# A selective-scan mixer and a mixture of experts on one NeuronCore: both phases in one program block, shared weights split during the last scan pass, four shared slabs beside the last routing, eight tile buffers

## The chip, the cores and the metric

The kernel runs on one core of a Trainium2 chip. The metric is device time in microseconds (us). Engines are named as in the profile: PE is TensorE's matmul, PEld its weight load, DVE is VectorE, ACT is ScalarE, POOL is GpSimd, SP is SyncE, which here issues DMAs only. PEclk is the granted clock of TensorE as a share of 2.4 GHz.

## The reference

The input is u, 4 sequences of 1024 tokens with 256 channels, float32. Two pre-norm blocks with residuals follow each other:

```python
x = u
x = x + mixer(layernorm(x))       # in_proj 256 -> 1288; causal conv of 4 taps; silu; softplus(dt);
                                  # states of 8 heads x 64 x 128, carried from chunk to chunk;
                                  # y = (y_diag + y_off + D * x) * silu(z); rms norm; out_proj 512 -> 256
xf = layernorm(x)                 # second block
y = swiglu(xf, sw1, sw2, sw3)     # shared: 256 -> 352 -> 256, silu(x @ w1) * (x @ w3) @ w2
weights, indices = top_k(softmax(xf @ gate_w), 2)
for e in range(8):                # routed: 256 -> 176 -> 256, each token with two of eight experts
    y = y + cw[:, e:e + 1] * swiglu(xf, rw1[e], rw2[e], rw3[e])
x = x + y
```

## The kernel before

The 4096 tokens are NS = 8 slabs of TOK = 512, each of CH = 4 chunks of 128. A float32 product is made of three float32r matmuls of high and low parts (`product`, L97 to L99), so each operand is first split: ScalarE copies the high part, VectorE subtracts it for the low part.

**Phase one**, `mixer` (L400), and **phase two**, `experts` (L1219), each open a program block of their own (`nc.Block()`); between them all engines meet. Every engine has its own program, whose order is written out by hand as a string of pieces. The digit behind a letter is a chunk or a block, and `+` means the next slab.

- Pieces of the mixer: X transposes the normalised tokens, L their statistics and N their norm, Z projects gate and dt, B projects and convolves one of six channel blocks (I its edge from the slab before), D turns dt into decay exponents, G their running sum, E chunk sums, S decay matrices, V a copy of the sum, A transposes of a chunk, Y states and outputs of a chunk with the gating by silu(z), W the skip D * x, T transposes of y, O the out-projection and the residual sum x_kept. C is ScalarE's share of E.
- Pieces of class `Routing` (L113), which do the second layernorm and the choice of experts for the slab before: P statistics, Q norm, M transposes, K gate logits, R softmax, top two and the slots in the sorted table (groups `ROUTED` = slabs (0,1), (2,3), (4,5), (6), (7)), U the scatter of the token rows into the table, four indirect DMAs of POOL per slab and choice (U0, U1; L368).

```python
        def run(eng, name, piece):
            step(piece, FRONT, -1, 1, NS)
            step(piece, " ".join(x for x in ORDER[name].split() if x.endswith("+")), -1, 1, NS)
            for s in range(NS):
                step(piece, ORDER[name], s // 2, s % 2, NS - 1 - s)
```

Phase two has three stages. In the first, `GAP`, three shared slabs (EARLY = 3, in the order `SHARED` = 6, 0, 1, 2, 3, 4, 5, 7) run on PE beside the weight splits, the routing of slab 7 and the tables of the sorted rows. H00 is the hidden layer of shared slab 0, block 0 (L97 to L99), D00 its down projection, S silu, G the gated product and its high part, L its low part, F adds the result to x, X splits the slab's tokens, W0 splits the shared weights and W1 to W4 the experts' (L1710), T makes the tables, C (POOL) the tables' constants, N counts rows. SP loads the weights, tokens and x of the slabs, writes nine blocks of blank rows (L1463) and waits for all scatters.

The second stage is a loop over TILES = 71 tiles of 128 sorted rows, in software pipeline: `tile_x` transposes the rows (L1543), `tile_f`, `tile_g`, `tile_d` do hidden, gate and down, VectorE scales the result (`tile_out`, L1798), POOL scatters it to a row per token and choice (L1840). POOL also copies each row's destination and weight (`read_rows`, L1834, L1835). Rows and outputs have four buffers each (`t % 4`), and a load needs its fourth predecessor's transposes and copies.

The third stage, `TAIL`, has the other five shared slabs and, as C on VectorE (`combine`, L1807), two additions of 1024 columns per slab of the scattered results; `store_out` stores a slab at a time.

## Time and profile before

| What | Value |
|---|---|
| Median of 3 runs | 823.84 us (821.97 to 825.31) |
| The profiled execution | 823.86 us, its span 821.8 us |
| PE busy, share of the span | 710.2 us, 86% (4102 matmuls) |
| PEld | 600.8 us, 73% |
| DVE | 564.1 us, 69% (1157 instructions) |
| ACT | 401.7 us, 49% |
| POOL | 424.9 us, 52% |
| Mean granted clock of PE | 0.93 |
| Moved by DMA | 69.41 MB, mean 84 GB/s |

Busy time of an engine is an average over stages that have different limits. The span falls into the mixer (to 490 us), the change of blocks and the first splits (to 506.2), three shared slabs beside the last routing (to 556.4), the tiles (to 732.3), five shared slabs and the end. What an edit is worth is read in its stage, at the wait that ends last there.

### The profile page before, as it was taken

The numbers are of one execution on the slowest core, as the hardware profiler recorded it, in microseconds if no ns is written. First come the engines' busy times: TensorE is split into PE (matmuls) and PEld (weight loads), VectorE is DVE, ScalarE is ACT, GpSimd is POOL, SyncE is SP. The second block draws the span as 40 slices with busy tenths as digits, with TensorE's granted clock in tenths as the row PEclk, the third lists the DMA queues.
The fourth block names the chain that finished last, engine by engine and source line by source line (L and its number), as shares of the span: only waits on it lengthen the run. The fifth ranks groups of instructions, "written<-read, shape, count | busy, mean of one in ns | idle before, by whom it ended". The sixth has DMA issues, their size and how long they took to land. (4 is left out here: it accounts for less than half of the span.)

```text
span 821.8 us, 14072 instructions
## 1 busy us (share of the span) xinstructions
PE 710.2 (86%) x4102; PEld 600.8 (73%) x4102; DVE 564.1 (69%) x1157; ACT 401.7 (49%) x892; POOL 424.9 (52%) x790
## 2 busy tenths in 40 slices
...
DMA packets 39656, 69.41 MB, mean 84 GB/s; under 512 B 5405, under 2 KB 29342, under 8 KB 39328
## 3 DMA queue, kind: packets, MB, share of 16 engines
...
## 5 line engine op out<-in xcount | busy, mean ns | idle before, releaser
L1840 POOL DMA_INDIRECT picked_outputs<-stage,dest x71 | 70.0, 985 | 84.9 <-DVE stage L1798 80.2
L994 DVE SCALAR_TENSOR_TENSOR acc<-bank,vecs,acc 128x509 f32<-128x509 f32 x144 | 106.7, 746 | 9.9 <-ACT acc L888 6.2
L802 PEld LDWEIGHTS bank<-xdt,mix 128*128 128x128 f32 x512 | 65.0, 199 | 17.3 <-issue 17.0
L368 POOL DMA_INDIRECT sorted_tokens<-xn,slot x64 | 65.5, 1024 | 19.3 <-issue 14.6
L1675 ACT ACTIVATE sv<-ebank 128x176 f32<-128x176 f32 x71 | 22.5, 317 | 96.4 <-PE ebank L1565 96.4
L97 PE MATMUL ebank<-xt_h,ws_l 128*128 128x512 f32 x96 | 42.0, 437 | 30.3 <-DVE ws_l L1710 18.2
L817 PE MATMUL bank<-wo_n,yt 128*128 128x256 f32 x256 | 62.9, 390 | 2.1 <-ACT yt L902 2.1
L802 PE MATMUL bank<-xdt,mix 128*128 128x128 f32 (+1 forms) x512 | 62.9, 278 | 0.0
L1177 POOL TENSOR_TENSOR y<-y,xd 128x512 f32<-128x512 f32 x32 | 43.9, 1372 | 33.4 <-DVE y L1036 33.4
L817 PEld LDWEIGHTS bank<-wo_n,yt 128*128 128x128 f32 x256 | 47.0, 193 | 8.4 <-ACT yt L902 2.8
L1785 DVE TENSOR_TENSOR sv<-ebank,sv 128x176 f32<-128x176 f32 x71 | 24.2, 341 | 40.9 <-ACT sv L1675 39.8
L1798 DVE TENSOR_SCALAR stage<-ebank,weight 128x256 f32<-128x256 f32 x71 | 34.3, 483 | 25.0 <-PE ebank L1593 20.0
L1563 PE MATMUL ebank<-wr_l,g_h 128*128 x142 | 48.5, 342 | 0.0
L867 ACT ACTIVATE decay<-bank 128x512 f32<-128x512 f32 x64 | 35.4, 600 | 26.6 <-PE bank L736 26.6
L1564 PE MATMUL ebank<-wr_h,g_l 128*128 x142 | 47.8, 337 | 0.0
L1565 PE MATMUL ebank<-wr_h,g_h 128*128 x142 | 47.8, 337 | 0.0
L1591 PE MATMUL ebank<-wr_l,g_h 88*128 x142 | 46.9, 330 | 0.2 <-issue 0.2
L97 PEld LDWEIGHTS ebank<-xt_h,ws_l 128*128 128x128 f32 x96 | 19.8, 207 | 36.8 <-issue 26.7
L888 ACT ACTIVATE acc<-bank,vecs 128x512 f32<-128x512 f32 x48 | 37.1, 772 | 15.7 <-PE bank L99 15.6
L97 PE MATMUL bank<-win_h,xnt_l 128*128 128x260 f32 x128 | 41.3, 323 | 3.7 <-ACT sz L872 2.2
L97 PE MATMUL bank<-xnt_h,win_l 128*128 128x512 f32 x96 | 43.0, 448 | 1.7 <-DVE acc L994 1.7
L1162 POOL TENSOR_TENSOR xcd<-xdt,decay 128x512 f32<-128x512 f32 x32 | 34.9, 1092 | 14.2 <-DVE xdt L1010 7.3
...
## 6 DMA issues: line engine op xcount, KB each, us to landing
...
```

Source lines behind the costliest of these rows:

```text
L97: nc.tensor.matmul(out, ll, rh, start=first, stop=False)
L368: G.indirect_dma_start(self.xs_d, bass.IndirectOffsetOnAxis(self.slot[:, j, at:at + 1], 0), self.xn[:, b, c, :], None).then_inc(self.scatt ...
L802: last = nc.tensor.matmul(bank[5][:, cols], mix[:, j % 2, h, :], xdt[:, j % 2, cols], start=True, stop=True)
L817: last = nc.tensor.matmul(bank[7][:, 0:DM], yt[:, j % 2, b, :], wo_n[:, b, :], start=b == 0, stop=b == KI - 1)
L888: sig(A(acc[:, g, :], bank[g][:, :], ACT.Identity, bias=vecs[:, V_BIAS + j:V_BIAS + j + 1], scale=vecs[:, tap:tap + 1]), acc_ready)
L994: sig(V.scalar_tensor_tensor(acc[:, g, late:], bank[g][:, 0:TOK - late], vecs[:, tap:tap + 1], acc[:, g, late:], ALU.mult, ALU.add), conv_ ...
L1177: sig(G.tensor_tensor(y[:, j % 2, :], y[:, j % 2, :], xd[:, j % 2, :], ALU.add), y_skip)
L1563: nc.tensor.matmul(out, xh, wr_l[:, :, :, at], start=k == 0, stop=False)
L1564: nc.tensor.matmul(out, xl, wr_h[:, :, :, at], start=False, stop=False)
L1565: last = nc.tensor.matmul(out, xh, wr_h[:, :, :, at], start=False, stop=k == KD - 1)
L1591: nc.tensor.matmul(out, gh, wr2_l[0:FH, h, at], start=h == 0, stop=False)
L1840: G.indirect_dma_start(y_d, bass.IndirectOffsetOnAxis(dest[:, t:t + 1], 0), yo[:, t % 4, :], None, bounds_check=2 * PICK - 1, oob_is_err=F ...
```

## The change

- One program block holds both phases. `build` opens it and hands it to both. Each engine's phase two begins with a wait for the last x_kept, and PE's also for the routing of slab 6.
- The orders of the mixer are now three tables per engine: `FRONT` (opening), `BODY` (seven passes) and `LAST`. In the opening PE does B2 and B3 ahead of G0, and ScalarE's Exp work stands together.
- `LAST` has pieces H: the high and low parts of the three shared weights and of slab 6's tokens on ScalarE and VectorE, and the tables' constants on POOL. The split weights lie in the memory of the in-projection's split weights. U1 of slab 5 goes to `GAP`.
- EARLY = 4: a fourth shared slab stands in `GAP`. H of the fifth one's block 0 is inside the tile loop, at its last tile.
- Tile buffers are DEEP = 8, POOL reads destinations six tiles ahead, x and tokens of later slabs are loaded during the tiles, and the split tokens have a second pair of buffers (`xts`).
- In the tail POOL adds the routed results of the last four slabs (C4 to C7) before VectorE's F, VectorE those of the first four behind it. The last four slabs are stored in halves.

```diff
+        self.wide_h = sb("wide_h", [P, KD, WIN], F32R)
+        self.wide_l = sb("wide_l", [P, KD, WIN], F32R)
+        self.xnt_h = sb("xnt_h", [P, KD, TOK], F32R)
+        self.xnt_l = sb("xnt_l", [P, KD, TOK], F32R)
...
+    def scalar_split(self, act, j):
+
+        A = self.nc.scalar.activation
+        need(act, self.z_ps, self.NS - 1, 2 * CH)
+        need(act, self.b_ps, self.NS - 1, NB)
+        if j < 3:
+            if j == 0:
+                act.wait_ge(self.raw_in.handle, 48)
+            hi, _, src = self.shared_weights(j)
+            sig(A(hi, src, ACT.Copy), self.wh_ready)
...
-        ORDER = {
-            "PE": "B3 Y2 M0 B4 G0 O0 A3 T1 K0 B5 Y3 S0 A0+ O1 E0 S1 T2 X0+ O2 R1 A1+ S2 T3 Y0+ S3 A2+ Z0+ "
-                   "O3 Z1+ Z2+ Z3+ T0+ B0+ B1+ Y1+ B2+",
-            "ACT": "Z1 Z2 Z3 D0 B0 B1 T0 B2 Q0 B3 G0 M0 O0 B4 A3 T1 B5 N0 C0 R0 S0 A0+ O1 E0 T2 X0+ S1 A1+ "
-                   "O2 S2 T3 S3 A2+ Z0+ O3",
-            "DVE": "L0 A2 T0 P0 D0 N0 B0 B1 Y1 Q0 B2 Y2 B3 G0 T1 A3 K0 B4 B5 R0 Y3 T2 A0+ R1 X0+ T3 R2 A1+ "
-                   "Y0+",
-            "POOL": "Y1 A2 I1 P0 Y2 D0 I2 T0 W1 I3 V0 T1 A3 I4 W2 Y3 I5 W3 O0 O1 Y0+ B0+ T2 A0+ U0 T3 W0+ L0+ "
-                   "O2 O3 A1+ U1 I0+",
+        FRONT = {
+            "PE": "X0 Z0 Z1 Z2 Z3 B0 B1 B2 B3 G0 B4 E0 B5 A0+ S0 S1 S2 X0+ S3 Y0+ Z0+ A1+ Z1+ A2+",
+            "ACT": "X0 Z0 Z1 Z2 Z3 D0 B0 B1 B2 G0 B3 B4 N0 B5 C0 E0 A0+ S0 S1 S2 S3 X0+ Z0+ A1+ Z1+ Z2+ A2+ "
+                   "Z3+ D0+",
+            "DVE": "X0 L0 D0 B0 B1 B2 N0 B3 G0 B4 B5 L0+ A0+ X0+ Y0+ A1+ N0+",
+            "POOL": "L0 I0 B0 B1 I1 I2 D0 B2 I3 I4 V0 Y0+ A0+ B0+ B3 W0+ B4 A1+ I5 L0+ B5",
         }
-        FRONT = "X0 L0 Z0 Z1 N0 Z2 Z3 D0 B0 I0 B1 I1 G0 V0 B2 I2 B3 I3 B4 I4 B5 I5 S0 E0 S1 C0 S2 S3"
+        BODY = {
+            "PE": "Z2 Z3 B0 Y1 B1 T0 M0 B2 Y2 O0 B3 G0 A3 K0 T1 B4 O1 B5 Y3 S0 T2 E0 A0+ O2 S1 R1 S2 X0+ S3 "
+                   "Y0+ A1+ T3 Z0+ O3 Z1+ A2+",
+            "ACT": "B0 Q0 B1 M0 T0 B2 G0 B3 A3 O0 T1 B4 B5 N0 O1 C0 R0 T2 S0 A0+ S1 E0 S2 X0+ O2 S3 T3 A1+ "
+                   "Z0+ O3 Z1+ Z2+ A2+ Z3+ D0+",
+            "DVE": "P0 T0 A2 D0 Q0 B0 Y1 B1 Y2 B2 T1 G0 B3 K0 A3 B4 T2 B5 R0 Y3 R1 A0+ R2 X0+ L0+ T3 Y0+ A1+ "
+                   "N0+",
+            "POOL": "P0 Y1 I0 A2 Y2 D0 I1 W1 T0 I2 W2 T1 I3 V0 A3 I4 O0 Y3 I5 B0+ W3 O1 T2 A0+ Y0+ U0 L0+ T3 "
+                   "O2 A1+ O3 W0+ U1",
+        }
+        LAST = {
+            "PE": "Y1 T0 O0 Y2 M0 A3 T1 O1 K0 Y3 T2 O2 T3 O3 R1",
+            "ACT": "H0 H1 T0 Q0 O0 M0 T1 A3 H2 O1 T2 H3 R0 O2 T3 O3",
+            "DVE": "P0 H0 A2 T0 Q0 Y1 T1 Y2 H1 A3 K0 T2 R0 Y3 T3 H2 R1 H3 R2",
+            "POOL": "A2 P0 Y1 T0 Y2 O0 W1 U0 T1 A3 U1 Y3 W2 H0 W3 T2 O1 O2 T3 O3",
+        }
...
+                    if kind == "U" and j and m == NS - 3:
+                        continue
...
-            step(piece, FRONT, -1, 1, NS)
-            step(piece, " ".join(x for x in ORDER[name].split() if x.endswith("+")), -1, 1, NS)
-            for s in range(NS):
-                step(piece, ORDER[name], s // 2, s % 2, NS - 1 - s)
-
-        block = ctx.enter_context(nc.Block())
+            step(piece, FRONT[name], -1, 1, NS)
+            for s in range(NS - 1):
+                step(piece, BODY[name], s // 2, s % 2, NS - 1 - s)
+            step(piece, LAST[name], (NS - 1) // 2, 1, 0)
...
-        EARLY = 3
+        EARLY = 4
+        LATER_LOADS = {16 + 8 * k: EARLY + k for k in range(3) if EARLY + k < NS - 1}
+        Y_ORDER = [4, 5, 0, 6, 1, 7, 2, 3]
         SHARED = [6, 0, 1, 2, 3, 4, 5, 7]
         assert NS == 8 and sorted(SHARED) == list(range(NS))
         GAP = {
-            "PE": "H00 H01 H02 M D00 K D01 H10 H11 R H12 D02 H20 D10 N D11 H21 D12 H22 D20 D21 D22",
-            "ACT": "X0 W0 Q W1 S00 S01 G00 W2 M G01 X1 S02 R G02 S10 W3 S11 W4 X2 G10 S12 G11 S20 G12 "
-                   "S21 G20 S22 G21 G22",
-            "DVE": "P X0 Q W0 W1 G00 L00 G01 W2 L01 K R0 G02 X1 R1 G10 L02 W3 R2 G11 X2 F0 G12 L10 L11 "
-                   "W4 G20 L12 T F1 L20 G21 G22 L21 L22 F2",
-            "POOL": "P C U60 U61 U70 U71",
+            "PE": "H00 H01 H02 D00 H10 H11 D01 H12 D02 M K H20 D10 D11 H21 H22 R N D12 H30 H31 D20 H32 D21 "
+                   "D22 D30 D31 D32",
+            "ACT": "S00 W1 G00 S01 X1 G01 S02 W2 S10 Q G02 S11 S12 G10 X2 M G11 S20 R G12 S21 W3 X3 G20 W4 "
+                   "S22 S30 G21 S31 G22 G30 G31 S32 X4 G32",
+            "DVE": "P G00 L00 G01 X1 G02 Q L01 G10 L02 W1 X2 G11 F0 L10 L11 K R0 G12 W2 G20 R1 L12 W3 R2 X3 "
+                   "G21 G22 L20 F1 G30 W4 L21 T L22 G31 L30 F2 G32 L31 L32 X4 F3",
+            "POOL": "P U51 U60 U70 U61 U71",
         }
         TAIL = {
-            "PE": "H30 H31 D30 H32 H40 D31 D32 H41 H42 D40 D41 H50 D42 H51 H52 H60 D50 H61 D51 D52 H62 "
-                   "D60 H70 D61 D62 H71 H72 D70 D71 D72",
-            "ACT": "X3 S30 S31 G30 S32 X4 G31 S40 G32 G40 S41 S42 G41 G42 X5 S50 S51 G50 S52 X6 G51 S60 "
-                   "G52 S61 G60 S62 X7 G61 G62 S70 S71 G70 S72 G71 G72",
-            "DVE": "X3 G30 L30 C0 X4 G31 G32 L31 L32 G40 L40 G41 F3 C1 G42 L41 L42 C2 X5 G50 G51 X6 G52 "
-                   "F4 L50 L51 L52 C3 G60 F5 L60 G61 X7 G62 L61 L62 C4 C5 G70 F6 G71 L70 L71 G72 L72 C6 "
-                   "F7 C7",
+            "PE": "H41 H42 H50 D40 D41 H51 D42 H52 H60 D50 D51 H61 D52 H62 H70 D60 H71 D61 D62 H72 D70 D71 "
+                   "D72",
+            "ACT": "S40 S41 G40 X5 X6 S42 G41 G42 S50 G50 S51 S52 G51 X7 S60 G52 G60 S61 S62 G61 S70 G62 S71 "
+                   "G70 S72 G71 G72",
+            "DVE": "G40 L40 X5 G41 L41 G42 L42 G50 X6 G51 F4 L50 G52 L51 C0 X7 G60 L52 C1 G61 F5 G62 L60 L61 "
+                   "G70 C2 L62 G71 C3 F6 L70 L71 G72 L72 F7",
+            "POOL": "C4 C5 C6 C7",
...
+        def turn(i, j):
+
+            return (i * SB + j + EARLY + 1) % 2
+
+        def xts(i):
+
+            if i < EARLY or (i - EARLY) % 2 == 0:
+                return xt_h, xt_l
+            return [flat3(w)[:, 4 * CH * DM:4 * CH * DM + KD * TOK].rearrange("p (k n) -> p k n", k=KD)
+                    for w in (wr_h, wr_l)]
...
             def load_tile(t):
-                if t >= 4:
-                    need(sp, t_x_ps, t - 4, 1)
-                    need(sp, dest_ready, t - 4, 2)
+                if t >= DEEP:
+                    need(sp, t_x_ps, t - DEEP, 1)
+                    need(sp, dest_ready, t - DEEP, 2)
                 row = sp.value_load(tab[t:t + 1, 0:1], min_val=0, max_val=ROWS - P)
-                sp.dma_start(xs[:, t % 4, :], xs_d[bass.ds(row, P), :]).then_inc(xs_in[t % 4].handle, 16)
+                sp.dma_start(xs[:, t % DEEP, :], xs_d[bass.ds(row, P), :]).then_inc(rows_in[t % DEEP].handle, 16)
...
             conv_done(sp, 0)
-            load_raw(0)
             load_raw(1)
-            load_x1(0)
+            load_raw(2)
             load_x1(1)
+            load_x1(2)
             load_weights(3)
             load_weights(4)
-            load_raw(2)
-            load_x1(2)
+            for i in range(3, EARLY + 1):
+                load_raw(i)
+                if i < EARLY:
+                    load_x1(i)
...
-            for t in range(4):
+            for t in range(TILES):
                 load_tile(t)
-            for t in range(4, TILES):
-                load_tile(t)
-                if t in (16, 24, 32):
-                    load_x1(t // 8 + 1)
-                if t == 40:
-                    load_raw(3)
-            for k in range(4):
-                sp.wait_ge(yo_stored[k].handle, 16 * ((TILES - 1 - k) // 4 + 1))
-            for i in range(NS):
+                if t in LATER_LOADS:
+                    load_x1(LATER_LOADS[t])
+                    if LATER_LOADS[t] > EARLY:
+                        load_raw(LATER_LOADS[t])
+            for k in range(DEEP):
+                sp.wait_ge(yo_stored[k].handle, 16 * ((TILES - 1 - k) // DEEP + 1))
+            for i in Y_ORDER:
                 load_y(i)
-            load_raw(4)
-            load_raw(5)
-            for i in range(NS):
-                store_out(i)
-            need(sp, stored, NS - 1, 16)
+            for i in range(EARLY + 3, NS - 1):
+                load_x1(i)
+                load_raw(i)
...
+            need(pe, r.x1_ready, NS - 1, CH)
+            need(pe, r.route, len(ROUTED) - 2, r.R_SLOT)
...
+                if t == TILES - 1:
+                    hidden(EARLY, 0)
...
+                if i >= EARLY:
+                    need(dve, combined, i - EARLY, 2)
+                elif m < NS - 2:
...
+            for t in range(6):
                 read_rows(t)
             for t in range(TILES):
-                if t + 2 < TILES:
-                    read_rows(t + 2)
+                if t + 6 < TILES:
+                    read_rows(t + 6)
                 scatter_tile(t)
+
+            play(TAIL["POOL"], {"C": combine})
...
+        block = ctx.enter_context(nc.Block())
```

ScalarE at the opening of the mixer, before: L840 is the silu of a conv block (xs), L888 the copy of its projection with the first tap (acc), L867 the exponentials of S (decay), L862 those of E.

```order
L888 ACTIVATE acc<-bank,vecs 128x512
L840 ACTIVATE xs<-acc 128x512
L867 ACT_TABLE_LOAD
L867 ACTIVATE decay<-bank 128x512 x2
L862 ACTIVATE ecs<-bank 128x64
L867 ACTIVATE decay<-bank 128x512 x2
L840 ACT_TABLE_LOAD
L840 ACTIVATE xs<-acc 128x512
L867 ACT_TABLE_LOAD
L867 ACTIVATE decay<-bank 128x512 x4
```

The same place now (xs is L937, acc L988, decay L967):

```order
L930 ACTIVATE xn<-u_ln,nb,rstd 128x256 x4
L986 ACTIVATE halo<-bank 128x3
L988 ACTIVATE acc<-bank,vecs 128x512
L937 ACTIVATE xs<-acc 128x512 x2
L962 ACT_TABLE_LOAD
L962 ACTIVATE ecs<-bank 128x64
L996 ACTIVATE bt<-bank 128x128
L967 ACTIVATE decay<-bank 128x512 x8
```

All Silu work of the first slab now stands ahead of one table load, and all Exp work behind it; two switches between them are gone.

VectorE in the mixer's last pass, before. L1039 gates the last chunk of y, L321 to L340 are the end of the routing of slab 6 (its R1 and R2).

```order
L321 TENSOR_TENSOR both<-pick 128x32
L324 TENSOR_REDUCE added<-both 128x8
L327 TENSOR_TENSOR seen<-seen,added 128x8
L1039 TENSOR_TENSOR y<-y,sz 128x512
L333 TENSOR_TENSOR place<-bank,base 128x32
L336 TENSOR_TENSOR placed<-pick,place 128x32 x2
L338 TENSOR_REDUCE slot_f<-placed 128x4 x2
L340 TENSOR_SCALAR slot<-slot_f 128x4 x2
```

Now (the gating is L1142, R1 begins at L366, and L240 is the low part of the third shared weight):

```order
L1128 TENSOR_TENSOR y<-bank,ecs 128x512
L1134 MEMSET st 128x512
L1139 TENSOR_TENSOR y<-y,bank 128x512
L1142 TENSOR_TENSOR y<-y,sz 128x512
L240 TENSOR_TENSOR wide_l<-ws_raw,wide_h 128x768
L366 TENSOR_REDUCE total<-shifted 128x4
L367 RECIPROCAL inv<-total 128x4
L368 TENSOR_TENSOR score<-shifted,inv 128x32
```

The gating of the last chunk has moved from behind R1 to ahead of it, and a split of 768 columns stands between them.

POOL at the hand-over, before. L403 and L1828 are the ends of one block's program and the start of the next, L368 the scatters.

```order
L1184 TENSOR_TENSOR rms<-mse,neg_half 128x1
L362 TENSOR_SCALAR xn<-row_of 128x4
L364 COPY xn<-cw 128x4
L368 DMA sorted_tokens<-xn,slot 33920x260 x4
L1181 TENSOR_SCALAR mse<-ssq 128x1
L1184 TENSOR_TENSOR rms<-mse,neg_half 128x1
L1193 TENSOR_TENSOR x_kept<-mixed,u_res 128x256 x2
L362 TENSOR_SCALAR xn<-row_of 128x4
L364 COPY xn<-cw 128x4
L368 DMA sorted_tokens<-xn,slot 33920x260 x4
L403 UNCONDITIONAL_BRANCH
L1828 UNCONDITIONAL_BRANCH
```

Now (x_kept is L1299, the scatters L421; the tables' constants, of which L474 to L480 are the last, stand ahead):

```order
L1283 TENSOR_TENSOR y<-y,xd 128x512
L1287 TENSOR_SCALAR mse<-ssq 128x1
L1290 TENSOR_TENSOR rms<-mse,neg_half 128x1
L1299 TENSOR_TENSOR x_kept<-mixed,u_res 128x256 x2
L1287 TENSOR_SCALAR mse<-ssq 128x1
L1290 TENSOR_TENSOR rms<-mse,neg_half 128x1
L1299 TENSOR_TENSOR x_kept<-mixed,u_res 128x256
L1939 UNCONDITIONAL_BRANCH
L405 TENSOR_SCALAR ve<-mv 128x4
L407 TENSOR_TENSOR rstd<-ve,neg_half 128x4
L415 TENSOR_SCALAR xn<-row_of 128x4
L417 COPY xn<-cw 128x4
```

The scatters of slab 5's and 6's rows no longer stand between the last chunks' x_kept; the constants do their work earlier, and one group of four scatters more comes behind the hand-over.

## Rows read from the trace of the kernel before

**Rows 1.** Windows of the span: PE, PEld, DVE, ACT, POOL busy us (instructions), PEclk, DMA, GB/s

```profile
106.00:430.00 324.00, 310.49 (x1815) 258.98 (x1814) 265.17 (x510) 209.38 (x453) 224.87 (x366) 0.96 0.16 55
430.00:490.00 60.00, 47.51 (x221) 35.41 (x219) 35.12 (x85) 17.08 (x40) 38.00 (x53) 0.83 0.08 27
490.00:506.20 16.20, 0.00 (x0) 0.00 (x1) 5.67 (x14) 6.00 (x10) 8.75 (x21) 0.55 0.44 165
506.20:556.40 50.20, 45.13 (x246) 38.74 (x246) 36.88 (x77) 26.07 (x34) 22.19 (x27) 0.94 0.57 176
556.40:732.30 175.90, 166.59 (x1136) 154.55 (x1136) 107.65 (x283) 66.54 (x215) 89.63 (x211) 0.97 0.37 114
732.30:822.00 89.70, 70.05 (x361) 58.81 (x360) 51.16 (x67) 22.05 (x38) 2.00 (x3) 0.93 0.41 153
```

**Rows 2.** Timeline, opening: start us, us, engine line op out<-in [idle before <-releaser]

```profile
35.00 0.80 PE L720 MATMUL bank<-causal,a_f 128*128 128x128 f32 x2 [5.94 <-POOL a_f L1110]
...
39.33 2.32 DVE L994 SCALAR_TENSOR_TENSOR acc<-bank,vecs,acc 128x509 f32<-128x509 f32 x3 [2.08 <-ACT acc L888]
...
52.06 1.28 ACT L840 ACT_TABLE_LOAD   x1
```

**Rows 3.** Waits of PE, 106 to 430 us: total us, times, longest

```profile
PE bank L809 <- DVE y L1039: 4.6, 6, 1.2
```

**Rows 4.** Timeline, the mixer's last pass

```profile
476.83 1.65 POOL L1177 TENSOR_TENSOR y<-y,xd 128x512 f32<-128x512 f32 x1 [3.64 <-DVE y L1036]
477.27 0.18 DVE L313 TENSOR_REDUCE total<-shifted 128x4 f32<-128x32 f32 x1
...
482.38 0.69 DVE L1039 TENSOR_TENSOR y<-y,sz 128x512 f32<-128x512 f32 x1
...
488.69 0.72 POOL L1193 TENSOR_TENSOR x_kept<-mixed,u_res 128x256 f32<-128x256 f32 x1 [0.55 <-ACT mixed L907]
```

**Rows 5.** Timeline of PE, last shared slab, at full clock

```profile
738.03 0.39 PE L98 MATMUL ebank<-xt_l,ws_h 128*128 128x512 f32 x1
738.26 0.40 PE L99 MATMUL ebank<-xt_h,ws_h 128*128 128x512 f32 x1
...
813.69 0.28 PE L98 MATMUL ebank<-ws_l,g_h 128*128 128x256 f32 x1
813.81 0.28 PE L99 MATMUL ebank<-ws_h,g_h 128*128 128x256 f32 x1
```

**Rows 6.** Timeline of VectorE, SyncE and GpSimd beside the last routing

```profile
515.77 3.16 DVE L1710 TENSOR_TENSOR wr_l<-stage,wr_h 128x1408 fp32r<-128x1408 f32 x2
...
524.13 0.35 SPq L1427 DMA_DIRECT2D ws_raw<-normalised_between  x1
...
543.39 8.55 SPq L1463 DMA_DIRECT2D sorted_tokens<-blank  x8
...
545.91 0.97 POOL L368 DMA_INDIRECT sorted_tokens<-xn,slot  x1 [0.31 <-issue]
```

**Rows 7.** Timeline of VectorE and GpSimd in the expert tiles

```profile
640.84 0.48 DVE L1798 TENSOR_SCALAR stage<-ebank,weight 128x256 f32<-128x256 f32 x1 [0.15 <-PE ebank L1593]
...
642.99 0.48 DVE L1798 TENSOR_SCALAR stage<-ebank,weight 128x256 f32<-128x256 f32 x1
...
729.44 0.98 POOL L1840 DMA_INDIRECT picked_outputs<-stage,dest  x1 [0.66 <-POOL weight L1835]
...
731.38 0.98 POOL L1840 DMA_INDIRECT picked_outputs<-stage,dest  x1 [0.64 <-POOL weight L1835]
```

**Rows 8.** Waits of PE, 555 to 732 us: total us, times, longest

```profile
PE ebank L1543 <- DMA stage<-sorted_tokens: 10.5, 18, 2.5
```

**Rows 9.** Timeline of PE and VectorE, last shared slabs

```profile
781.19 0.47 PE L97 MATMUL ebank<-xt_h,ws_l 128*128 128x512 f32 x1 [2.15 <-ACT xt_h L1641]
...
815.97 2.48 DVE L1807 TENSOR_TENSOR x_kept<-x_kept,wr_h 128x1024 f32<-128x1024 f32 x2
```

**Rows 10.** Tile y on GpSimd: ns min/median/max, first to last us

```profile
L1177 POOL TENSOR_TENSOR y<-y,xd x32: 1257/1280/1655, 71.8 to 476.8; 128x512 f32<-128x512 f32 x32
```

More of the change, by code:

```diff
@@ L1229, in experts @@
         TILES = 2 * NS * CH + E - 1
+        DEEP = 8
         PICK, ROWS, REG, xs_d = r.PICK, r.ROWS, r.REG, r.xs_d
@@ L1874, in _, with combine @@
-            play(GAP["POOL"], {"P": lambda: r.pool_piece(pool, "P", 0, NS - 1), "C": constants,
-                               "U": lambda m, j: r.pool_piece(pool, "U", j, m)})
-            for t in range(2):
+                    .then_inc(yo_stored[t % DEEP].handle, 16)
+            def combine(i):
+                m = SHARED[i]
+                if m < NS - 2:
+                    pool.wait_ge(x1_in[m].handle, 16)
+                else:
+                    need(pool, r.xn_ready, m, CH)
+                pool.wait_ge(rows_in[i].handle, y_loaded(i))
+                for k in range(2):
+                    if k:
+                        need(pool, combined, i - EARLY, 1)
+                    sig(G.tensor_tensor(flat(x1[m]), flat(x1[m]), flat(yb[i][:, k]), ALU.add), combined)
```

271 lines of the change are left out of this document (149 added, 122 removed).

## The prediction

> **What bounds the kernel now.** I read the windows by stage first [rows 1]. In the mixer's steady part, 106 to 430 us, TensorE (PE) is busy 310.5 of 324 us at a mean granted clock of 0.96 of 2.4 GHz: six passes of 54 us, bound by PE. At 430 the picture changes. The last pass has no next slab to project, PE is busy 47.5 of 60 us at 0.83, and between 490 and 506.2 it does nothing: that is the change of program blocks, the split of the shared weights, and PE's wait for it. Three shared slabs follow to 556.4, then 71 expert tiles in 175.9 us, then five shared slabs and the end in 89.7 us. So the time lies on PE's path all through, and the question for each edit is how much of PE's idle and half-speed time it removes. PE's own work hardly changes.
>
> **Opening of the mixer.** PE waits 5.9 us for a_f, standing at G0 ahead of the third conv block; VectorE's conv chain for that block, which sets the first A0, starts at 39.33 only [rows 2]. The new order puts B2 and B3 ahead of G0. The two earlier blocks leave VectorE at 33.5 (39.33 less 2.1 us idle, and by the same timeline 1.1 us of cum copies and 2.6 us of waiting for cum), so 5.8 us become free, less the copies that come back: 4.7. ScalarE also loads its Exp table once where it switched Exp, Silu, Exp: two loads of 1.28 us [rows 2], on the path because A0 needs the last Silu. Together 7.3; I take **-7** (from -4 to -10).
>
> **Steady passes.** The tables give the same pieces in nearly the same order. The long chain of the routing (R1) now comes before A0 on VectorE, beside PE's decay matmuls; before, PE waited 4.6 us at the transposes of y, its largest entry in the list of waits [rows 3]. All its idle time there is 13.5 us [rows 1], and the clock (0.96) costs at most another 13. I take **-3**. The bounds are -15 and, as nothing excludes a worse fit of POOL's scatters, +8.
>
> **Last pass and hand-over.** The last gate of y waited on VectorE behind R1, from 477.27 to 482.38, and POOL's four scatters stood ahead of the last x_kept, done at 489.4 [rows 4]. Now T3 stands before R1, the scatters go earlier, four more go into the next phase, and three weight splits and the tile constants are added. By the rows: y with its skip at 478.5, gate 479.4, transposes to x_kept some 5.4 us more, 485. PE's first shared matmul waits besides for R1 (5.1), one split of ws (about 1), the slab's own split (1.3) and R2 (1.5), all on VectorE after 479.4: about **488.7 in place of 506.2**, 17.5 us earlier. The splits cost nothing else: PE idles 12.5 us in that pass [rows 1].
>
> **Four slabs beside the last routing.** One slab is 36 matmuls of 512 columns, one each 0.23 us, and 36 of 256, one each 0.12 [rows 5]: 12.7 us. Four are 51. Routing on PE adds 4, half speed at the start about 3 (0.94 over 50.2 us in the same stage now), waits 3. That would end at 549.5. But it won't: the fourth slab's tokens are a new late thing. SP sends them behind the second half of the down weights, which waits for the second wide split (W2, 3.16 us on VectorE). From that split's end to the next slab's load is now 5.2 us (518.9 to 524.13) [rows 6]. In the new order W2 follows routing step R0, that follows nine pieces of PE (21 us): W2 ends near 522.4, the load is issued at 527.6, lands 4.9 later, is split by 535, where PE is ready at 531. Tables follow H30 and a split, near 542.5; then eight padding stores, 8.55 us on SP, as now from 543.39. POOL's 20 scatters (16 now) at 0.97 + 0.31 us [rows 6] end near 551 with their landing. So tiles start where they start now: **0** (from -4 to +6), with **one slab more done**. The whole 17.5 us is spent here.
>
> **Tiles.** Of 71 tiles, PE waits 18 times for a tile's rows, 10.5 us by its own count [rows 8]; and each wait also delays what follows. Tiles without such a wait come every 2.15 us (640.84 to 642.99 [rows 7]), while the mean is 2.43 (175.9 us less 9.1 for the first tile and 6.2 for the last four by the timeline, over 66). With eight buffers a load may be issued eight tiles ahead, 17 us against 2.1 us of transfer. The next limits are close, but lower: POOL's shortest step from scatter to scatter is 1.94 us (729.44 to 731.38), and VectorE is busy 107.7 us over 71 tiles, 1.52 each [rows 1]. First and last tiles as now, 66 at 2.155: 157.5. The first piece of the next slab (12 matmuls, 2.8 us) is put inside. I add 1.7 for leftover waits: 162 against 175.9, **-14** (from -6 to -15.5).
>
> **Tail.** Five slabs now take 81.8 us from the last tile matmul to the last down matmul (814.1 [rows 5]), 16.4 each. Their work is 12.7; the rest is waits for the token split (2.15 us each, three times near it [rows 9]) and the half clock after each (0.93 over the stage). In the change a second pair of buffers lets the split run one slab ahead, its tokens are loaded during the tiles, and PE doesn't pause at the stage's start. Four slabs less the piece already done: 48.0, plus 5 for waits: 53. **-29** (from -20 to -33). The additions of routed results for the last four slabs move to POOL: by its rate for such an add, 1.28 us per 512 columns, 5.1 us a slab, 20 in all, done before the last down matmul.
> After the last matmul there are now 7.7 us: two additions, two more of 1.24 for the routed part [rows 9], the store. The last two go and the store is halved: **-3**.
>
> **Sum:** -7 - 3 + 0 - 14 - 29 - 3 = -56. The profiled execution took 823.9 us (span 821.8), the median of the runs is 823.8, so both give the same: **768 us**.
>
> **Rivals.**
> 1. *The tiles don't speed up.* Loads four deep are late because POOL reads a tile's destination only after an older scatter; the chain of waits runs through exactly that. Against it: eight deep, this read is six tiles ahead. If something else holds tiles at 2.43 (POOL at 1.94 leaves little), 175.9 + 2.8 instead of 162: **785**.
> 2. *The tail is held by the adds.* POOL's adds and VectorE's run together for the first time on these tiles. POOL's add of two SBUF tiles took 1257 ns alone and up to 1655 beside VectorE [rows 10]. With 0.4 us more on the 20 VectorE operations of the tail that read SBUF twice, all on the path, 8 us more: **776**. The Trainium skill, GPSIMD Engine Reference, Specifications, says that GpSimd shares its SBUF interfaces with VectorE and contends with VectorE instructions that have two SBUF inputs. By that rule this rival would be the outcome; VectorE is busy only 51 of 90 us there [rows 1], so most of it should be covered.
> 3. *The start of the tiles slips*, by the late fourth slab, or by a table or scatter that VectorE's fuller queue delays: 6 us, **774**.
> 4. *The mixer gains all its idle time*, -15 in place of -3: **756**.
> 5. *Slower.* A fixed order is as good as its worst wait. If POOL's scatters (two groups of four, 5.1 us each, on an engine busy 225 of 324 us [rows 1]) now stand ahead of the rstd or the state decay that PE needs next, each pass lengthens by up to one group's 5.1 plus what PE loses at half clock. It decides from 8 us a pass, as seven passes then cost the 56; with 9 it gives **831**. In the trace only one such wait (5.1 us, last pass) shows, in the same order of pieces: unlikely.
> That the change doesn't do what it says: a load that still waits for its fourth predecessor is excluded by the code, eight buffers and eight semaphores.
>
> **How the numbers follow.** Forecast 0.50, rival 1 0.08, rival 2 0.14, rival 3 0.12, rival 4 0.13, rival 5 0.02, a small net gain by several misses 0.01. The forecast's own terms give 748 to 785 by their bounds, hardly all at once. With rivals 1 to 4 and two of them together (798): **748 to 798**. A measurement tells 0.5% from no change: faster 0.97, same 0.01, slower 0.02.
>
> **What would show it.** Right: no PE gap between the mixer's last matmul and the first shared one beyond 5 us; a first shared matmul near 479 (488.7 less 10); expert tiles every 2.15 us with no idle for sorted_tokens; four slabs in the tail at 13 to 14 us each, the clock near 1.00. Wrong: passes of the mixer at 54 us or more; tiles at 2.3 or more with idle time on POOL; PE waiting at the down matmuls of the tail for VectorE, while POOL adds.

## The result, and the profile after

The changed kernel takes **786.0 us** (median of 4 runs, 784.4 to 786.9) where the kernel before took 824.6 on the same chip: a ratio of 0.953, 95% interval 0.949 to 0.957. The forecast was 768, its range 748 to 798. The gain is 38.6 us, not 56.

| Stage | before, us | after, us | measured | forecast |
|---|---|---|---|---|
| To the last x_kept of slab 0 | 125.8 | 112.5 | -13.3 | -7 |
| Six passes, to slab 6's last x_kept | 322.4 | 338.5 | **+16.1** | **-3** |
| To PE's first shared matmul | 58.1 | 40.7 | -17.3 | -17.5 |
| Shared slabs in the gap, to the first tile | 50.2 | 70.0 | +19.7 | +17.5 |
| Tiles, to PE's last tile matmul | 175.6 | 159.2 | -16.4 | -14 |
| Tail, to the last down matmul | 81.8 | 57.4 | -24.4 | -29 |
| End | 8.0 | 4.4 | -3.6 | -3 |
| Span | 821.8 | 782.6 | -39.2 | -56 |

(Each border is the start of the instruction named, in the timelines; x_kept is GpSimd's last for the slab. The row of the passes, 19 us off, alone holds more than the whole error.)

First the changed kernel's windows, with the columns of [rows 1], cut at these borders (the last two at the instruction's end); below them the six passes before, cut alike:

```profile
112.50:451.00 338.50, 315.19 (x1775) 259.15 (x1773) 257.15 (x514) 201.35 (x440) 225.75 (x365) 0.94 0.15 53
451.00:491.70 40.70, 27.68 (x142) 20.84 (x142) 25.27 (x60) 12.58 (x28) 31.70 (x55) 0.92 0.09 29
491.70:561.70 70.00, 58.89 (x319) 50.22 (x319) 46.40 (x98) 33.59 (x48) 26.98 (x32) 0.94 0.57 171
561.70:721.20 159.50, 158.63 (x1149) 153.84 (x1150) 107.41 (x284) 62.80 (x214) 89.79 (x211) 0.98 0.43 129
721.20:778.50 57.30, 49.85 (x276) 43.11 (x274) 44.86 (x45) 16.52 (x29) 24.71 (x10) 0.94 0.56 211
```

```profile
125.80:448.20 322.40, 305.48 (x1766) 253.34 (x1764) 263.50 (x514) 201.76 (x437) 224.91 (x366) 0.96 0.16 55
```

In the six passes PE's idle time grew from 16.9 to 23.3 us, and the busy time of the same matmuls from 305.5 to 315.2 at a lower clock (0.94, was 0.96): of the 16.1 us, 6.4 are idle time and 9.7 clock. The tiles are almost without idle time. PE's waits from 110 to 430 us tell what is new in the passes (columns as in [rows 3]):

```profile
PE bank L269 <- DVE cum_s L1107: 11.3, 6, 2.1
PE bank L259 <- ACT xn L296: 3.8, 12, 1.1
PE bank L914 <- ACT yt L1002: 1.9, 2, 0.9
```

L269 is K0, the gate logits of the routing. It waits once in each pass for VectorE's low part of cum. The wait did not exist before. Here is one of the six in the timeline, PE and then VectorE:

```profile
243.90 0.40 PE L817 MATMUL bank<-causal,a_f 128*128 128x128 f32 x2
...
244.47 0.60 PE L873 MATMUL bank<-ident,xs 128*128 128x128 f32 x4
247.00 1.92 PE L269 MATMUL bank<-gate_w,xt 128*128 128x8 f32 x16 [1.93 <-DVE cum_s L1107]
...
245.14 0.69 DVE L1142 TENSOR_TENSOR y<-y,sz 128x512 f32<-128x512 f32 x1 [1.24 <-POOL y L1283]
245.75 0.21 DVE L1106 COPY cum_q<-cum 32x128 f32<-32x128 f32 x1
...
246.56 0.30 DVE L1107 TENSOR_TENSOR cum_s<-bank,cum 32x128 f32<-32x128 f32 x1
```

G0 (L817) writes the running sum into bank 6; VectorE must copy it out (L1106, L1107) before K0 may write there. The old table had O0, A3 and T1 between G0 and K0 on PE. The new one has A3 alone, and on VectorE the gating T1 (L1142), itself waiting for GpSimd, stands ahead of the copies. K0 itself is 16 matmuls of 8 columns. And the clock falls after the wait:

```profile
244.00:248.00 4.00, 2.07 (x20) 1.86 (x18) 2.70 (x7) 2.78 (x8) 3.75 (x5) 1.00 0.00 0
248.00:252.00 4.00, 4.00 (x22) 3.39 (x22) 3.59 (x6) 1.19 (x3) 3.92 (x5) 0.76 0.02 4
252.00:256.00 4.00, 4.00 (x15) 3.16 (x14) 2.84 (x4) 1.11 (x4) 2.28 (x4) 0.81 0.00 0
256.00:260.00 4.00, 4.00 (x25) 3.06 (x25) 3.34 (x6) 4.00 (x9) 1.01 (x5) 1.00 0.00 0
```

At the start of the tiles, PE waits 5.4 us for the first rows. GpSimd's and SyncE's rows there:

```profile
534.46 0.72 POOL L415 TENSOR_SCALAR xn<-row_of 128x4 f32<-128x4 f32 x1 [27.38 <-DVE slot L393]
...
553.78 0.96 POOL L421 DMA_INDIRECT sorted_tokens<-xn,slot  x1 [0.30 <-issue]
...
544.71 9.24 SPq L1570 DMA_DIRECT2D sorted_tokens<-blank  x8
559.57 3.70 SPq L1542 DMA_DIRECT2D stage<-sorted_tokens  x4
...
561.69 0.69 PE L1650 MATMUL ebank<-ident,stage 128*128 128x128 f32 x2 [5.36 <-DMA stage<-sorted_tokens]
```

GpSimd idles 27 us for slab 7's slots, though slab 6's second group (U61) needs none of them: it stands behind U70. The last scatter lands 4.9 us after its issue, at 558.7, and it is for this landing that SyncE waits ahead of the first load of rows (waits of SyncE, 555 to 562 us: total us, times, longest); the padding stores have landed by 555.6:

```profile
SPq L1574 <- DMA sorted_tokens<-xn,slot: 4.7, 1, 4.7
```

Last, the tail. VectorE, GpSimd and PE beside the late additions (L1965 and L1917 add routed results, L1824 splits tokens, L1868 gates, L1872 makes a low part):

```profile
729.69 10.85 POOL L1965 TENSOR_TENSOR x_in<-x_in,wr_l 128x1024 f32<-128x1024 f32 x4 [6.19 <-DMA wr_l<-picked_outputs]
746.11 6.63 POOL L1965 TENSOR_TENSOR x_kept<-x_kept,wr_h 128x1024 f32<-128x1024 f32 x2
...
733.17 5.09 DVE L1824 TENSOR_TENSOR xnt_l<-ws_raw,xnt_h 128x512 fp32r<-128x512 f32 x2
738.18 0.68 DVE L1868 TENSOR_TENSOR sv<-ebank,sv 128x512 f32<-128x512 f32 x1
...
743.83 6.72 DVE L1917 TENSOR_TENSOR x_kept<-x_kept,stage 128x1024 f32<-128x1024 f32 x2
750.47 3.42 DVE L1824 TENSOR_TENSOR wr_l<-xt,wr_h 128x512 fp32r<-128x512 f32 x2
753.82 0.68 DVE L1868 TENSOR_TENSOR sv<-ebank,sv 128x512 f32<-128x512 f32 x1
...
755.24 0.55 PE L97 MATMUL ebank<-wide_h,g_l 128*128 128x256 f32 x1 [6.74 <-ACT g_h L1766]
```

Two splits take 5.09 us instead of 1.29 (those of 724.3 us, ahead of GpSimd's additions), two additions 6.72 instead of 2.48 [rows 9], while the gating, one of whose inputs is in PSUM, keeps its 0.68. The gating of the seventh slab stands behind them, and PE waits for it.

### The profile page after: what moved, and what is told of

It is laid out like the page before. It is cut to its first block, busy times and chain, and to the rows that moved or that the text cites. A ratio compares the mean times of both kernels' runs of the same rounds, so it can differ in the third digit from the quotient of the medians.

```text
span 782.6 us, 14072 instructions
## 1 busy us (share of the span) xinstructions
PE 697.4 (89%) x4102; PEld 597.8 (76%) x4102; DVE 556.8 (71%) x1149; ACT 392.6 (50%) x890; POOL 449.0 (57%) x798
## 4 chain that ended last, share of the span: by engine, by line
PE 58%; POOL 15%; DVE 10%; issue 6%; ACT 5%; DMA 3%; SPq 0%; DVEq 0%; POOLq 0%; ACTq 0%
POOL sorted_tokens L421 5%; PE bank L914 5%; PE bank L899 4%; PE bank L97 3%; PE bank L99 3%; PE ebank L1670 3%; PE bank L98 3%; PE ebank L1672 3%; PE ebank L1671 3%; PE ebank L97 2%; PE ebank L98 2%; PE ebank L99 2%; PE ebank L1698 2%; DVE acc L1097 2%; PE bank L269 2%
## 5 line engine op out<-in xcount | busy, mean ns | idle before, releaser
L1097 DVE SCALAR_TENSOR_TENSOR acc<-bank,vecs,acc 128x509 f32<-128x509 f32 x144 | 107.6, 748 | 22.9 <-ACT acc L988 19.2
L421 POOL DMA_INDIRECT sorted_tokens<-xn,slot x64 | 64.9, 1015 | 19.2 <-issue 14.3
L899 PEld LDWEIGHTS bank<-xdt,mix 128*128 128x128 f32 x512 | 62.9, 193 | 15.9 <-issue 15.9
L914 PE MATMUL bank<-wo_n,yt 128*128 128x256 f32 x256 | 68.0, 413 | 6.3 <-ACT yt L1002 6.3
L914 PEld LDWEIGHTS bank<-wo_n,yt 128*128 128x128 f32 x256 | 52.4, 212 | 16.2 <-ACT yt L1002 7.2
L899 PE MATMUL bank<-xdt,mix 128*128 128x128 f32 (+1 forms) x512 | 61.2, 273 | 0.0
L1283 POOL TENSOR_TENSOR y<-y,xd 128x512 f32<-128x512 f32 x32 | 41.1, 1285 | 25.3 <-DVE y L1139 25.1
L97 PE MATMUL bank<-xnt_h,wide_l 128*128 128x512 f32 x96 | 47.4, 494 | 3.8 <-DVE acc L1097 3.8
L988 ACT ACTIVATE acc<-bank,vecs 128x512 f32<-128x512 f32 x48 | 37.2, 775 | 22.5 <-PE bank L99 22.5
L97 PE MATMUL bank<-wide_h,xnt_l 128*128 128x260 f32 x128 | 41.2, 322 | 2.6 <-DVE xnt_l L1082 1.5
L967 ACT ACTIVATE decay<-bank 128x512 f32<-128x512 f32 x64 | 35.2, 600 | 14.8 <-PE bank L833 14.8
L98 PE MATMUL bank<-xnt_l,wide_h 128*128 128x512 f32 x96 | 42.0, 437 | 0.0
L99 PE MATMUL bank<-xnt_h,wide_h 128*128 128x512 f32 x96 | 41.8, 435 | 0.0
L1120 DVE TENSOR_TENSOR mix<-decay,bank 128x1024 f32<-128x1024 f32 x32 | 38.8, 1214 | 3.5 <-ACT bt L996 2.5
```

What stands on the lines that cost most here:

```text
L97: nc.tensor.matmul(out, ll, rh, start=first, stop=False)
L98: nc.tensor.matmul(out, lh, rl, start=False, stop=False)
L99: return nc.tensor.matmul(out, lh, rh, start=False, stop=last)
L421: G.indirect_dma_start(self.xs_d, bass.IndirectOffsetOnAxis(self.slot[:, j, at:at + 1], 0), self.xn[:, b, c, :], None).then_inc(self.scatt ...
L899: last = nc.tensor.matmul(bank[5][:, cols], mix[:, j % 2, h, :], xdt[:, j % 2, cols], start=True, stop=True)
L914: last = nc.tensor.matmul(bank[7][:, 0:DM], yt[:, j % 2, b, :], wo_n[:, b, :], start=b == 0, stop=b == KI - 1)
```

## The experiments

Times are medians; where no other is named, the edit is of the changed kernel. They ran on four chips, on which the kernel before took 825.8 to 828.0 us. The changed kernel was run again on one of them, beside "K0 behind B4", "U61 ahead of U70" and "C0 later"; the others have no repeat of it on their own chip:

> The changed kernel once more, beside the three edits of it that run on the same chip. Expected: 786 us (784 to 787), and in its trace what the first one has: PE waits for cum_s at the gate logits 6 times, 11.3 us in all; first expert tile at 561.7 us; one wait of 6.7 us at a down matmul in the tail.

It took 783.4 us (780.3 to 783.7), span 778.5, with the same waits: 11.0 us for cum_s, 6.7 at the down matmul. Over all traces in which the passes are unedited this wait is 11.0 to 11.3 us, but the six passes take 334.7 to 341.4, since the clock does not fall equally often behind it. So stages are compared in the traces, and times, between chips above all, only beyond some 4 us.

**K0 behind B4.**

```diff
-            "PE": "Z2 Z3 B0 Y1 B1 T0 M0 B2 Y2 O0 B3 G0 A3 K0 T1 B4 O1 B5 Y3 S0 T2 E0 A0+ O2 S1 R1 S2 X0+ S3 "
+            "PE": "Z2 Z3 B0 Y1 B1 T0 M0 B2 Y2 O0 B3 G0 A3 B4 K0 T1 O1 B5 Y3 S0 T2 E0 A0+ O2 S1 R1 S2 X0+ S3 "
```

> Steady passes of the mixer: PE does the gate logits (K0) behind the projection of the fifth block (B4) instead of right behind A3, which leaves VectorE time to free their bank (its four cum copies). Theory 1, that the passes grew by this wait: the 11.3 us of waiting at K0 fall below 2 us, the half clock that follows each wait goes too, and the kernel is 11 to 16 us faster, 770 to 775 us. Rival, that VectorE or GpSimd, fuller in the new order, hold the passes at 56 us anyway: the wait moves to the next piece (B5 or the transposes of y), the pass keeps its length, and the time stays within 3 us of 786.

769.0 us (767.5 to 769.8), 14.3 less. The wait for cum_s is 3.2 us; T1 now stands right before O1, which waits for yt:

```profile
PE bank L914 <- ACT yt L1002: 6.9, 9, 0.9
PE bank L259 <- ACT xn L296: 3.7, 12, 1.1
PE bank L269 <- DVE cum_s L1107: 3.2, 6, 0.7
```

The six passes take 327.8 us, the clock is 0.97. Of the 10.4 us that they lost against the repeat, 3.7 are idle time of PE (22.9 to 19.3 us), since part of the wait moved to yt and 3.2 us stayed where under 2 were expected. The other 6.7 are the same matmuls at a higher clock. The rival, that the pass keeps its length, is refuted.

**K0 between T1 and O1**, in the same table:

```diff
-            "PE": "Z2 Z3 B0 Y1 B1 T0 M0 B2 Y2 O0 B3 G0 A3 K0 T1 B4 O1 B5 Y3 S0 T2 E0 A0+ O2 S1 R1 S2 X0+ S3 "
+            "PE": "Z2 Z3 B0 Y1 B1 T0 M0 B2 Y2 O0 B3 G0 A3 B4 T1 K0 O1 B5 Y3 S0 T2 E0 A0+ O2 S1 R1 S2 X0+ S3 "
```

> The changed kernel with K0 behind B4 and T1, ahead of O1 (the earlier edit had it behind B4, ahead of T1: 769.0 us). If the wait at K0 was all that matters, 766 to 770: the waits for cum_s fall below 1 us and those for yt, 10.4 us between 110 and 480 us in the earlier edit, halve. If VectorE or GpSimd now bound the pass, the time stays at 769 with the waits moved elsewhere.

764.4 us (762.2 to 766.3), a little below the 766 to 770 expected, and the passes 322.9 us, as the kernel before (322.4). Their window:

```profile
110.50:433.40 322.90, 303.73 (x1774) 246.17 (x1773) 256.62 (x514) 200.65 (x439) 227.14 (x366) 0.98 0.16 55
```

The waits for cum_s are gone from the list; PE waits instead 4.1 us for mixed, and 3.6 for yt, which had 6.9. What K0's place had cost is then 338.2 - 322.9 = **15.3 us** (12 to 18 by the spread of the unedited passes): 3.8 of idle time and 11.5 of busy time at a lower clock, 0.94 against 0.98. And the new tables, freed of it, are no faster than the old: their idle time is 19.2 us, where it was 16.9. What VectorE's order adds, with T1 ahead of G0's copies, was not tried by itself.

**U61 ahead of U70.**

```diff
-            "POOL": "P U51 U60 U70 U61 U71",
+            "POOL": "P U51 U60 U61 U70 U71",
```

> GpSimd at the hand-over: the second group of slab 6's scatters (U61) goes ahead of the first of slab 7's, where GpSimd sits idle for 27 us. Theory 1, that the tiles start late because 12 scatters stand behind the last routing: the scatters end 5 to 7 us earlier (at 548 to 550 us), the padding stores (end 554 us) set the start, and the first tile comes at 558.4 instead of 561.7: 3 us faster, 783 us. Rival, that the padding stores and the end of PE's fourth slab hold the start by themselves: the first tile stays at 561 to 562 and the time at 786.

778.6 us, but the runs spread from 774.9 to 783.2. In the trace the scatters end at 551.2, and the padding stores at 556.0. SyncE now waits for these stores:

```profile
SPq L1491 <- DMA sorted_tokens<-blank: 1.2, 1, 1.2
```

From the first shared matmul to the first tile it is 67.2 us. The first trace of the changed kernel has 70.0 and its repeat 68.7, and the ten traces with this stretch unedited have 67.3 to 70.4. So theory 1 holds for what was waited for: the last scatters held the start and now the padding stores do. But these stand so close behind that the gain of this stretch is 3 us at most, and the time doesn't show one.

**C0 later in the tail**, on VectorE:

```diff
-            "DVE": "G40 L40 X5 G41 L41 G42 L42 G50 X6 G51 F4 L50 G52 L51 C0 X7 G60 L52 C1 G61 F5 G62 L60 L61 "
+            "DVE": "G40 L40 X5 G41 L41 G42 L42 G50 X6 G51 F4 L50 G52 L51 X7 G60 L52 C0 G61 F5 C1 G62 L60 L61 "
```

> Tail: on VectorE the first two additions of routed results (C0) go behind the token split of slab 7 and the gating of the seventh shared slab's first block. They took 6.72 us instead of 2.48, beside GpSimd's additions, and PE stood 6.74 us for the gating behind them. Theory 1, contention: operations with two SBUF inputs on VectorE last until GpSimd's addition lets them in, so what matters is which of them stands ahead of the gating. The wait of 6.74 us falls to under 3 (the split X7 still stands there, 3.4 us), the half clock behind it shrinks, 4 to 6 us faster, 780 to 782 us. Rival, that the gating is late for its inputs from PE or for the loads of routed results: no change, the wait stays above 5.

778.6 us (773.0 to 780.6). The wait fell from 6.7 to 3.9 us, not to under 3, and the tail to 55.6 us (57.0 to 58.4 unedited); the split X7 took 5.68 us for its two halves this time. As far as it goes, it bears out theory 1, that the order counts; the time itself is at the edge of the spread.

**All additions on VectorE**, behind F as before, whole stores, GpSimd silent:

```diff
-            "DVE": "G40 L40 X5 G41 L41 G42 L42 G50 X6 G51 F4 L50 G52 L51 C0 X7 G60 L52 C1 G61 F5 G62 L60 L61 "
-                   "G70 C2 L62 G71 C3 F6 L70 L71 G72 L72 F7",
-            "POOL": "C4 C5 C6 C7",
+            "DVE": "G40 L40 X5 G41 L41 G42 L42 G50 X6 G51 F4 L50 G52 L51 C0 X7 G60 L52 C1 G61 F5 G62 L60 C2 L61 "
+                   "C3 G70 L62 G71 C4 F6 L70 C5 L71 G72 L72 C6 F7 C7",
+            "POOL": "",
```

> The changed kernel with the additions of routed results back on VectorE for all eight slabs, behind its F, and stores of whole slabs; GpSimd does nothing in the tail. Theory, contention: with GpSimd silent, VectorE's splits take 0.65 us each and its additions 1.24 again, the wait of 6.7 us at the down matmul and the half clock behind it are gone (-8 us), while the end grows by the last slab's two additions and the longer store (+3.4): about 779 us beside the 783 of the changed kernel on the same chips, and from the last tile's matmul to the end 57 us in place of 62. Rival, that VectorE's own load was the reason: with 10 us more of additions on it the waits of PE grow and the tail takes 63 us or more.

776.5 us (772.2 to 780.6). The stretch from the last tile's matmul to the last down matmul is **50.3 us** in place of 57.0 to 58.4, the end 8.0 in place of 4.4. What GpSimd's silence does to one instruction, by the line of the split, nanoseconds min/median/max, in the changed kernel and then here:

```profile
L1824 DVE TENSOR_TENSOR xnt_l<-ws_raw,xnt_h x10: 678/692/2875, 502.9 to 735.4; 128x512 fp32r<-128x512 f32 x10
```

```profile
L1819 DVE TENSOR_TENSOR xnt_l<-ws_raw,xnt_h x10: 677/684/693, 496.9 to 724.4; 128x512 fp32r<-128x512 f32 x10
```

With ten us of additions more, VectorE makes PE wait 1.7 us in the whole tail. Contention is shown, and its cost is 7 us of the tail (5.5 of PE's idle time and 1.5 of clock), half of which this edit gives back at the end; VectorE's load as the reason is refuted.

**Four tile buffers**, destinations read two tiles ahead, as before the change (`DEEP = 4`):

> The changed kernel with the tile loop as before: four buffers and destinations read two tiles ahead. If the buffers are what made the tiles faster, the steps from tile to tile return to a mean of 2.43 us with some 18 waits of PE for a tile's rows, and the kernel is 19 us slower than the changed one, 802 us. Rival, that something else did it (other loads between the tiles, a fuller clock): steps stay near 2.15 and the time at 783.

802.0 us (800.0 to 804.0). The mean step from tile to tile, the last three left out, is 2.49 us, and the tiles take 181.6 us against 158.2 to 160.7 in the traces with eight buffers and the same gap. PE's waits in the tiles:

```profile
PE ebank L1650 <- DMA stage<-sorted_tokens: 15.4, 16, 3.5
```

**Eight buffers, read two ahead** (`t + 6` back to `t + 2`):

> The changed kernel with eight buffers, but GpSimd reads a tile's destination and weight two tiles ahead of its scatter, as before, instead of six. Theory, buffers alone: a load waits only for the tile eight before it, so rows are there in time and nothing changes, 783 us, steps of 2.15 us. Rival, that the early reading is half of the gain: VectorE's scaling then waits for the weight copy as it did before (0.58 us at one tile), steps of 2.2 to 2.3 us, 788 to 794 us.

779.4 us (775.8 to 782.0), steps of 2.15 us: the buffers alone do it.

**G0 ahead of B2** on PE in the opening:

```diff
-            "PE": "X0 Z0 Z1 Z2 Z3 B0 B1 B2 B3 G0 B4 E0 B5 A0+ S0 S1 S2 X0+ S3 Y0+ Z0+ A1+ Z1+ A2+",
+            "PE": "X0 Z0 Z1 Z2 Z3 B0 B1 G0 B2 B3 B4 E0 B5 A0+ S0 S1 S2 X0+ S3 Y0+ Z0+ A1+ Z1+ A2+",
```

> The changed kernel with G0 back ahead of B2 on PE in the opening, the rest of the opening as changed. The prediction gave this reorder 4.7 of its 7.3 us. Then PE waits some 5 to 6 us for a_f, B2's conv starts as much later, and slab 0's last x_kept comes at 114 to 118 us instead of 109 to 112.5, the kernel 4 to 6 us slower than the changed one (783): 788 us. Rival, that the gain of the opening came from the single table load and the other moves, since PE waits 4.9 us for the last silu before A0 in any case: slab 0 ends within 1.5 us of before, the time stays at 783.

785.2 us (780.8 to 786.8), not told apart by the time. In the trace PE waits 6.0 us for a_f, as forecast; slab 0's last x_kept comes at 112.9 us, earlier than the 114 to 118 expected. The first A0 starts at 47.0 us, where six traces with the changed opening and as early a start of PE (10.2 to 10.3 us) have it at 42.9 to 43.7, 43.3 on average: **3.7 us** for G0.

**A0 behind S**, PE and ScalarE (C0 is ScalarE's silu of the last conv block; the list of pieces ahead of the prediction gives it to E, wrongly):

```diff
-            "PE": "X0 Z0 Z1 Z2 Z3 B0 B1 B2 B3 G0 B4 E0 B5 A0+ S0 S1 S2 X0+ S3 Y0+ Z0+ A1+ Z1+ A2+",
-            "ACT": "X0 Z0 Z1 Z2 Z3 D0 B0 B1 B2 G0 B3 B4 N0 B5 C0 E0 A0+ S0 S1 S2 S3 X0+ Z0+ A1+ Z1+ Z2+ A2+ "
+            "PE": "X0 Z0 Z1 Z2 Z3 B0 B1 B2 B3 G0 B4 B5 S0 E0 S1 S2 S3 A0+ X0+ Y0+ Z0+ A1+ Z1+ A2+",
+            "ACT": "X0 Z0 Z1 Z2 Z3 D0 B0 B1 B2 G0 B3 B4 N0 B5 S0 E0 S1 C0 S2 S3 A0+ X0+ Z0+ A1+ Z1+ Z2+ A2+ "
```

> The changed kernel with the second half of its opening in the old order on PE and ScalarE: all four S pieces and E ahead of A0, and the silu of the last conv block (C0) between the exponentials, so that ScalarE changes its table twice more. G0 stays early. Slab 0's last x_kept came at 125.8 us before and at 110 to 112.5 in the changed kernel; G0 alone gave 3.5 of this. If the order around A0 gave the rest, that x_kept comes at 117 to 121 us here and the kernel takes 790 to 793 us beside 783. Rival, that only the two table loads counted (2.6 us, as the prediction had it): 112 to 115 us, and 785 to 787.

789.4 us (787.7 to 791.2). Slab 0 ends at 117.2 us, 4.7 to 8.0 later than in the seven traces whose opening and passes are unedited (4.7 to 6.8 beside the three of them in which PE starts as late, at 10.9 to 11.1 us). The time is 3.4 and 6.0 above the changed kernel's two medians, on other chips. PE waits again for the second decay and for mix, while its wait of 4.9 us for the last silu ahead of A0 is gone:

```profile
51.91 0.50 PE L830 MATMUL bank<-closed,ident_r 128*128 128x512 f32 x1 [2.63 <-ACT decay L967]
57.09 1.11 PE L797 MATMUL bank<-ident,xn 128*128 128x128 f32 x4 [2.58 <-DVE mix L1120]
```

**Combined**: K0 behind B4, U61 early, C0 late, and the tables T ahead of the last weight split on VectorE. The one edit that no run above has:

```diff
-                   "G21 G22 L20 F1 G30 W4 L21 T L22 G31 L30 F2 G32 L31 L32 X4 F3",
+                   "G21 G22 L20 T G30 L21 F1 L22 G31 W4 L30 F2 G32 L31 L32 X4 F3",
```

> All together: K0 behind B4 (was 14 us faster than the changed kernel), U61 ahead of U70, the tables (T) ahead of the last weight split and of two gatings on VectorE, so that the padding stores start 3 to 4 us earlier, and C0 behind the split and gating in the tail. With the tables earlier, PE's own work on the fourth slab sets the start of the tiles, and PE waits under 1 us for the first tile's rows. Expected 761 us (757 to 766). If the padding stores did not hold the start, 764 to 767; if the tables delay PE's H32 or D21 on their way, the first tile stays where e1 has it and the time is 766 to 769.

766.5 us (763.9 to 769.1), above the 761 hoped for and in the range of the last case named. The first rows now come ahead of PE's need. But F1, put behind T, holds PE 3.6 us at the third slab's down projection, so the first tile comes only 66.9 us after the first shared matmul. What the tables gain, F1 loses.

**Combined again**: K0 between T1 and O1, F1 ahead of T, and every addition on VectorE, those of the last four slabs (A) ahead of F:

```diff
-            "DVE": "G40 L40 X5 G41 L41 G42 L42 G50 X6 G51 F4 L50 G52 L51 C0 X7 G60 L52 C1 G61 F5 G62 L60 L61 "
-                   "G70 C2 L62 G71 C3 F6 L70 L71 G72 L72 F7",
-            "POOL": "C4 C5 C6 C7",
+            "DVE": "G40 L40 X5 G41 L41 G42 L42 G50 X6 G51 A4 F4 L50 G52 L51 C0 X7 G60 L52 A5 G61 F5 G62 L60 C1 "
+                   "L61 A6 G70 L62 G71 C2 F6 L70 A7 L71 G72 L72 C3 F7",
+            "POOL": "",
```

> Like the combined kernel before it (766.5 us, its profiled span 762.2), with three edits more. The additions of routed results are all on VectorE, those of the last four slabs ahead of F, and GpSimd is silent in the tail: no wait of PE above 1.5 us there, tail matmuls 50 to 51 us in place of 54.4, end still 4.4: -4 us. F1 stands ahead of the tables, which takes away PE's wait of 3.6 us at the third slab's down projection: -2 us, as the first tile's rows then come last. K0 stands between T1 and O1, which hides O1's wait for yt: -2 us or nothing. Expected 759 us (755 to 763). Rival: the additions, all on one engine now, make PE wait for gatings in the tail, 764 or more.

**755.2 us** (752.4 to 759.2, 6 runs), a ratio of 0.915 to the kernel before (0.911 to 0.919), and the fastest kernel here. Its windows at the same borders, passes, gap, tiles and tail:

```profile
108.00:432.40 324.40, 305.22 (x1775) 248.75 (x1773) 255.12 (x514) 201.56 (x440) 226.66 (x366) 0.98 0.16 55
...
474.70:539.70 65.00, 58.84 (x319) 50.22 (x320) 44.73 (x96) 33.58 (x48) 27.45 (x36) 0.95 0.61 187
539.70:697.90 158.20, 156.51 (x1151) 151.88 (x1150) 108.45 (x285) 62.72 (x214) 89.17 (x207) 1.00 0.44 129
697.90:748.10 50.20, 48.25 (x276) 41.60 (x275) 41.00 (x53) 16.74 (x29) 1.97 (x2) 1.00 0.61 231
```

The same number of matmuls (1775) takes 305.2 us of busy time in the passes where the changed kernel needed 315.2: that difference is clock, 0.98 against 0.94. From the first shared matmul to the first tile it is 65.0 us: with scatters, tables and F1 all early, PE no longer waits for the first rows. The end is 5.8 us where 4.4 was expected, since C3 stands ahead of F7.

## Why the prediction was right and where it was wrong

**The direction and the range hold**, the size is 17 us short, and one step explains it. That the range holds is in part luck. The passes missed by 19 us, the tail by 5 and the gap by 2, and an opening 6 us and tiles 2 us better than forecast took part of it back. By the bounds of its terms the prediction gave 748 to 785 (they add up to 743 and 805), and 786 is just outside. What took it in is the 798 for two rivals together, which by their own prices reach 793 at most, and the wait that made the difference is in none of them. Two of the prediction's own signs of being wrong came: passes of 54 us or more (56.4), and PE waiting at a down matmul while POOL adds. "The tables give the same pieces in nearly the same order": the pieces, yes, but in the six passes K0 had moved from three pieces behind G0 to one. The steady passes were forecast at -3 and came at +16. The ends of that term, -15 and +8, were too narrow as well: the upper one came from GpSimd's scatters, the place that one would suspect, and not from a list of what each moved piece waits for. The run with K0 between T1 and O1 gives back 15.3 of the 19 us; the -3 itself did not come either (322.9 us against 322.4). Rival 5 had the right kind of mechanism, a wait put ahead of PE in every pass together with half clock, but at another place and at 8 us a pass; it is 2.5.

**The opening** was undersized, 13.3 us for 7.3. The part of G0 was near (4.7 forecast, 3.7 measured). The order around A0 was priced at two table loads, 2.6 us; put back, it cost 4.7 to 8.0 us of the stage, as PE's waits for decay and mix (2.6 us each) came back too, and those the prediction did not count. What is left, some 2 to 5 us, was not tried; the orders of VectorE and GpSimd changed too.

**The hand-over** came to 0.2 us of the forecast (-17.3 for -17.5), by the argument as it stood: y's gating ahead of R1 (31.7 us after slab 6's last x_kept, 31.2 forecast), constants and splits in PE's idle time. The terms written out there give 488.3, not 488.7.

**The fourth slab** cost 19.7 us for 17.5. Counted from the first shared matmul, the load of its tokens was forecast at 38.9 us (527.6 less 488.7) and came at 34.9, the padding stores' table at 53.8 and 51.8. But the scatters were to have landed at 62.3, and the last one ended on GpSimd only at 63.0 and landed at 66.9, as three groups stood behind the last routing, where before two did. So rival 3 happened in a small part (2.2 us), and PE waited 5.4 us.

**The tiles**: -16.4 for -14. Steps of 2.15 us, as counted (2.155), no leftover waits; rival 1 is refuted, and the run with four buffers shows the cause.

**The tail**: -24.4 for -29. Rival 2 is what happened. It was priced at 0.4 us on each of 20 operations, 8 us. Eight operations paid, up to 2.2 us each and 12 together, and what counted was one wait of 6.7 us and half clock behind it: 7 us, as the silent GpSimd shows. Without it the tail is at 50.3 us, better than the 53 counted, and tail and end together take 58.3 us for 61.7. "Most of it should be covered" was wrong, since the additions came together, right ahead of a gating that PE needs. **The end** was right (-3.6 for -3). Rival 4, that the mixer loses all its idle time, did not happen in any version.
